# Self-attention's beginning reordered: Wo's low part in eight pieces behind the first rows, key factors before values, the first softmax before group 1's rotations

## The diff under test

GpSimd clears the keys first, waits for the first scaled rows, and then makes the low part of W_o in eight pieces instead of two halves; TensorE waits for them just before the first step. TensorE spreads the key factors of group 0 before it projects its values, and VectorE computes the factors after one turn instead of three. For group 1 the keys are projected, then come the scores of tile 0, then the queries and the square sums; ScalarE reads its queries after the exponentials, and VectorE and GpSimd do its first three turns and rotations after the softmax of tile 0.

```diff
 PLAIN = len(PLAIN_BANKS)
 CLEARS = 2
 SWAP_DMAS = 4
+WO_PIECES = 8
 POW_MEAN = 2048.0
 ROUTE_LINKS = 12
 
...
                     for j in range(4):
                         project_pair(ph, g, j)
                 else:
-                    project_gram(g)
-                    for j in range(KPAIR + 4):
-                        project_pair(ph, g, j)
+                    first_keys(g)
+                    first_queries(g)
+
+            def first_keys(g):
+                project_gram(g)
+                for j in range(KPAIR):
+                    project_pair(SELF, g, j)
+
+            def first_queries(g):
+                for j in range(KPAIR, KPAIR + 4):
+                    project_pair(SELF, g, j)
 
             def second_work(ph, g):
                 s = att[ph]
...
                     return
                 for j in range(4, 8):
                     project_pair(ph, g, KPAIR + j)
+                if type(g) is int and g == 0:
+                    spread_factors(0)
                 for i in range(GT):
                     project_v(g, KPAIR + NPAIR + i, i)
 
...
                 if ph == SELF:
                     square_sums(0)
                 second_work(ph, 0)
-                if ph == SELF:
-                    spread_factors(0)
+                transpose_rows(ph, 1)
+                if ph == CROSS:
+                    first_work(ph, 1)
+                    scores(ph, 0, 0, 0)
+                else:
+                    pe.wait_ge(att[SELF]["hT_hi"], 2)
+                    pe.wait_ge(att[SELF]["hT_lo"], 2)
+                    first_keys(1)
+                    scores(ph, 0, 0, 0)
+                    first_queries(1)
+                    square_sums(1)
                     pe.wait_ge(pr["hi_s"], 8)
-                    pe.wait_ge(pr["lo_wo"], 2)
-                transpose_rows(ph, 1)
-                first_work(ph, 1)
-                if ph == SELF:
-                    square_sums(1)
-                scores(ph, 0, 0, 0)
+                    pe.wait_ge(pr["lo_wo"], WO_PIECES)
                 for t in range(STEPS):
                     step(ph, 0, t)
                 with pe.Fori(1, PASSES - 1) as it:
...
                 work(ph, 0, 0, False)
                 work(ph, 0, 0, True)
                 rows_high(ph, 1)
-                work(ph, 1, 1, False)
                 group_of[0] = 0
+                if ph == CROSS:
+                    work(ph, 1, 1, False)
+                else:
+                    read_gram(1)
+                    for j in range(KPAIR):
+                        read_pair(ph, 1, 1, j)
                 for b in range(2):
                     exps(ph, 0, 0, b)
+                if ph == SELF:
+                    for j in range(KPAIR, KPAIR + 4):
+                        read_pair(ph, 1, 1, j)
                 for t in range(STEPS):
                     step(ph, 0, t)
                 with act.Fori(1, PASSES - 1) as it:
...
                     h_times_gram(0)
                     for j in range(KPAIR):
                         read_keys(0, 0, j)
-                    turn(0, 0, 0, range(3))
+                    turn(0, 0, 0, range(1))
                     scales(1, 1, 1)
-                    turn(0, 0, 0, range(3, ROTS))
+                    turn(0, 0, 0, range(1, ROTS))
                     k_scale(0, 0)
                     v_low(0, 0)
                     rows_low(ph, 1)
                     h_times_gram(1)
                     for j in range(KPAIR):
                         read_keys(1, 1, j)
-                    turn(1, 0, 1, range(3))
                 softmax_shift(ph, 0, 0)
                 softmax_sum(ph, 0, 0)
+                if ph == SELF:
+                    turn(1, 0, 1, range(3))
                 for t in range(STEPS):
                     step(ph, 0, t)
                 with dve.Fori(1, PASSES - 1) as it:
...
                     for g in range(2):
                         add_squares(g)
                         pool.wait_ge(att[SELF]["sq_added"], 2 * (g + 1))
-                        rotate(g, 0, g, range(3 if g else ROTS))
+                        if g == 0:
+                            rotate(0, 0, 0, range(ROTS))
                 normalise(ph, 0, 0)
+                if ph == SELF:
+                    rotate(1, 0, 1, range(3))
                 for t in range(STEPS):
                     step(ph, 0, t)
                 with pool.Fori(1, PASSES - 1) as it:
...
                     step(ph, PASSES - 1, t)
 
             attention(CROSS)
-            for i, half in enumerate(halves_of_heads):
-                pool.wait_ge(pr["hi_s"], 7 + i)
-                tt(W_o[:, half, 1, :], Wo_raw[:, half, :], W_o[:, half, 0, :], ALU.subtract).then_inc(pr["lo_wo"], 1)
-            pool.wait_ge(pr["lo_wo"], 2)
             pool.wait_ge(pr["lo_s"], 6)
             clear_keys()
+            pool.wait_ge(att[SELF]["norm_rows"], 1)
+            for i in range(WO_PIECES):
+                part = slice(i * H // WO_PIECES, (i + 1) * H // WO_PIECES)
+                pool.wait_ge(pr["hi_s"], 7 + i // (WO_PIECES // 2))
+                tt(W_o[:, part, 1, :], Wo_raw[:, part, :], W_o[:, part, 0, :], ALU.subtract).then_inc(pr["lo_wo"], 1)
+            pool.wait_ge(pr["lo_wo"], WO_PIECES)
             attention(SELF)
             pool.wait_ge(pr["hi_e"], 5)
             tt(W_d[:, 1], q_flat[1][:, 0:2048].rearrange("p (e c) -> p e c", e=E), W_d[:, 0], ALU.subtract
```

## The program it belongs to

```python
x = x + xattn(layernorm(x), ctx_1024, mask)   # 64 x 64 rows of 256; 16 heads of 128, 8 kv heads
x = x + ffn(layernorm(x))
def ffn(x):
    h = rmsnorm(x, ln1_w)
    q, k, v = rmsnorm(h @ wq, qnorm_w), rmsnorm(h @ wk, knorm_w), h @ wv   # 16, 4, 4 heads of 128
    q, k = rope(q), rope(k)                   # the first 64 of 128 elements
    x1 = x + softmax(causal(q @ k.T / sqrt(128))) @ v @ wo
    return x1 + moe(rmsnorm(x1, ln2_w))       # 8 experts, the top 2
```

## Baseline

| | us |
|---|---|
| median of 3 runs | 1856.57 (1851.9 to 1857.27) |
| profiled execution, its time | 1856.15 |
| profiled execution, span of the trace | 1854.2 |
| TensorE matmuls busy | 1741.6 (94%) |
| VectorE busy | 1282.4 (69%) |
| ScalarE busy | 736.6 (40%) |
| GpSimd busy | 642.0 (35%) |

### Its profile

How to read it: one execution, slowest core, us unless ns; L and a number is a source line. 1 busy time by engine, 2 the same in 40 slices (tenths; PEclk the granted TensorE clock), 3 DMA queues, 4 the chain that set the end, 5 groups by cost and what they waited for, 6 DMA issues and landing times.

```text
span 1854.2 us, 35354 instructions
## 1 busy us (share of the span) xinstructions
PE 1741.6 (94%) x12177; PEld 1568.6 (85%) x12177; DVE 1282.4 (69%) x3001; ACT 736.6 (40%) x1541; POOL 642.0 (35%) x497
## 2 busy tenths in 40 slices
PE   6799999999999976799999999999999988999998
PEld 5798898989889866799888888888988977887887
DVE  4466777767777785666666676666666666886776
ACT  4334343444434342344333434433334343444443
POOL 0111111111111124444444444444444405565665
PEclk8999999999999997899999999999999997999999
DMA  4000010101101041111111111111111131111100
GB/s 163 4 26 27 27 40 25 37 25 32 33 25 37 26 146 29 40 38 46 44 39 44 45 41 37 44 42 38 45 45 45 37 92 61 35 44 60 34 12 23
DMA packets 102355, 80.41 MB, mean 43 GB/s; under 512 B 9601, under 2 KB 100869, under 8 KB 101765
## 3 DMA queue, kind: packets, MB, share of 16 engines
q1 hardware_dynamic: 102276, 79.41, 14.9%
HBM read 41.62 MB, written 16.78 MB: 31 GB/s over the span
## 4 chain that ended last, share of the span: by engine, by line
PE 82%; DVE 10%; issue 3%; ACT 2%; DMA 1%; SPq 1%; POOL 1%; DVEq 0%; POOLq 0%; ACTq 0%
PE b_proj L487 28%; PE b_out L487 19%; PE b_score L487 18%; PE b_pv L487 10%; PE b_pv L713 3%; PE b_misc L487 2%; DVE keys L1435 2%; DVE U L1225 1%; PE b_misc L565 1%; DVE keys L1421 1%; DVE summed L1374 1%; DMA qT<-in_L_xattn_Wo_dram 1%; ACT prob L1016 1%; DVE qT L1606 1%; ACT k_sq L982 1%
## 5 line engine op out<-in xcount | busy, mean ns | idle before, releaser
L487 PE MATMUL b_proj<-hT,weights 128*128 128x256 f32 x3456 | 434.6, 285 | 13.9 <-DVE keys L1421 12.3
L487 PEld LDWEIGHTS b_proj<-hT,weights 128*128 128x128 f32 x3456 | 422.3, 193 | 16.9 <-issue 15.1
L487 PE MATMUL b_out<-weights,U 128*128 128x512 f32 (+1 forms) x2048 | 396.0, 346 | 3.3 <-DVE summed L1375 3.3
L487 PEld LDWEIGHTS b_out<-weights,U 128*128 128x128 f32 x2048 | 314.6, 190 | 75.8 <-issue 15.6
L1679 POOL TENSOR_TENSOR prob<-prob,sm 128x512 f32<-128x512 f32 x128 | 140.4, 1117 | 590.0 <-DVE sm L1345 394.0
L487 PEld LDWEIGHTS b_score<-keys,qT 128*128 128x128 f32 x2048 | 249.6, 193 | 4.6
L487 PE MATMUL b_score<-keys,qT 128*128 128x64 f32 (+1 forms) x2048 | 247.1, 274 | 0.0
L1225 DVE TENSOR_TENSOR U<-b_pv,U 128x512 fp32r<-128x512 f32 x256 | 164.5, 683 | 90.1 <-ACT U L919 89.6
L919 ACT ACTIVATE U<-b_pv 128x512 fp32r<-128x512 f32 x256 | 139.6, 595 | 209.9 <-PE b_pv L487 208.9
L919 ACT ACTIVATE qT<-b_proj,norm_w 128x256 f32<-128x256 f32 x256 | 107.4, 471 | 143.9 <-PE b_proj L487 143.9
L487 PE MATMUL b_pv<-PT,V 64*128 64x256 f32 (+1 forms) x1152 | 153.8, 338 | 8.0 <-DVE U L1225 4.3
(11 more groups left out here) (152 smaller groups left out, 2407.6 us busy)
## 6 DMA issues: line engine op xcount, KB each, us to landing
mask_rot<-qT SPq DMA_DIRECT2D x256, 64.0 KB, 2.0
xin<-in_x_dram SPq DMA_DIRECT2D x16, 256.0 KB, 2.8
res<-in_x_dram SPq DMA_DIRECT2D x16, 256.0 KB, 2.9
x_scratch<-summed SPq DMA_DIRECT2D x32, 128.0 KB, 2.1
y_scratch<-ln_out SPq DMA_DIRECT2D x32, 128.0 KB, 2.1
xin<-y_scratch SPq DMA_DIRECT2D x16, 256.0 KB, 2.7
res<-y_scratch SPq DMA_DIRECT2D x16, 256.0 KB, 2.8
mask_rot<-keys SPq DMA_DIRECT2D x64, 64.0 KB, 2.0
```

The source lines that it names most:

```text
L487: return nc.tensor.matmul(dst, lhsT, rhs, start=start, stop=stop, skip_group_check=True)
```

## Measured

The kernel now needs 0.8% less time.

The kernel after takes 1840.27 us (median of 6 runs, 1839.34 to 1841.68) against 1855.32 us (6 runs, 1851.9 to 1857.27) for the kernel before in the same comparison: a ratio of 0.992, 95% interval 0.991 to 0.993, or 15.05 us less.

The account below looks back on a forecast made before the run. No engine was taken as full in self-attention's first 80 us, where a chain through TensorE, VectorE, GpSimd and DMA decides; TensorE limits afterwards. -6 + 0.5 - 4 = -9.5 us gave 1847 us, range 1840 to 1853.

Parts of the forecast that it names:

- the subtraction's move: Start of self-attention: GpSimd's subtraction for Wo placed behind the first rows no longer stretches their statistics; -6 us in all.
- the earlier key factors: Group 0's factors before its values: nothing gained, and the second turn also waits for the statistics; +0.5 us.
- the earlier first softmax: Tile 0's scores and softmax ahead of group 1's queries, square sums and turns; -4 us after about half is given back.
- 1 us kept by the clearing of the keys: First rows' statistics: the clearing now lands on them and keeps perhaps 1 us; TensorE's transposes some 8 us earlier.
- the give-back of 3.5 us: Behind the first rows: four or so VectorE operations on TensorE's path each lose up to a piece, say 3.5 us.
- The clock: TensorE behind the first rows: a shorter pause should leave its clock up and give about 1.5 us.
- The gain of the scores: Tile 0's scores on TensorE: moved ahead of four query pairs and the square sums, about 8 us.
- the give-back: Group 1's late turns, behind the softmax: the third needs a swap that waits for GpSimd; about half given back.

## Review

### Why the prediction was right in direction and range, and too small

A fall of 9.5 us to 1847, between 1840 and 1853, was forecast; the time fell by 15.05 us to 1840.27, only 0.27 us inside the range. All three parts acted by the mechanism named, but one of the costs put into the sum did not exist. The forecast split the change into the subtraction's move (-6 us), the earlier key factors (+0.5) and the earlier first softmax (-4).

**The main cause is the place of GpSimd's subtraction for Wo.** Put back where it was, with the rest of the change kept, the kernel takes 1852.25 us in two halves and 1852.2 us in eight pieces: 11.0 of the 15.05 us are gone. Before the change the subtraction ran beside the statistics of the first rows, and two VectorE operations on two numbers per partition took 4.12 and 4.42 us; after it they take 0.16 us each, and TensorE's first transposes start at 690.46 us in place of 699.71. The forecast said 8 us earlier, with 1 us kept by the clearing of the keys, which took the subtraction's place; it was 9.25. Before the change the clearing had itself held a third of these operations for 1.83 us, which the forecast did not count. After the change the same operation took 0.45 us, 0.3 us more than the others: it came just before the first of two clearings of 1.8 us ended. That it met so little of the clearing is a matter of timing that the forecast had not worked out.

**The step that failed is the give-back of 3.5 us.** It was argued that the eight pieces would hold some four VectorE operations behind the first rows for up to a piece each. They held none: the low part of the rows and the product of the rows with their Gram rows (it serves the square sums) took 0.69 us each, the four readings of the keys 2.81 us together, as ever. Two halves of 4.5 us in the new place did not hold them either (1841.62 us). These operations take one input from PSUM, the memory in which this kernel's matmuls leave their results. The statistics' operations that were held have their inputs in SBUF, the memory of its other tiles on the chip. Beside a half of 4.5 us, the product with the Gram rows took 0.69 us; with its other input taken from SBUF as well, and nothing else moved on VectorE, it took 4.09. The Trainium skill (SBUF — State Buffer, Who interferes with whom) says the same: a VectorE instruction with two SBUF inputs contends with a GpSimd instruction that reads SBUF, and one with at most one SBUF input outside the two-port modes does not. The traces agree, by 4.09 against 0.69 us. So where the inputs lie should have been read from each line ahead of counting collisions.

**Eight pieces were not what helped.** Eight pieces in the old place gave 1852.2 us, no better than two halves there: a chain of dependent VectorE operations met one piece after another and was held 0.87 to 1.2 us eight times.

**The clock.** 1.5 us was forecast for a TensorE whose clock stays up behind a shorter pause. The first four transposes took 0.63 us in place of 1.09. The rest varied between executions: the first queries came 9.44 us behind the transposes before the change and 8.95 us in the profiled execution after it (granted clock 0.69 from 694.4 to 698.7 us). They came 7.44 to 7.45 us behind in three further traces with the subtraction in its new place: with the two halves, with the first softmax put back, and with the key factors put back. In these the same 24 key products took 3.04 us in place of 4.17. That is a gain of 0.5 us in the profiled execution after the change and of 2 us in those three, on either side of the 1.5 us forecast.

**The earlier key factors cost, as forecast.** Group 1's transposes lost 1.53 us against the first queries, where 0.5 was forecast. With the factors put back behind the values the loss fell by 1.0 us: VectorE's second turn stands behind the statistics, and GpSimd's second rotation waited 3.88 us for it, which delays the next swaps and the key scaling. In the whole time (1838.58 us without this part) the cost is not shown: in the traces step 1 comes at the same moment with and without it (773.31 and 773.38 us), and the 2.0 us difference arises behind it.

**The earlier softmax gained more than forecast.** With it undone the kernel takes 1848.3 us in the median, 7 to 8 us more, where 4 was forecast (the executions spread from 1844.84 to 1851.71 us); the stretches of the two traces give 6.78 us. The gain of the scores was sized well (8.71 us against 8), and the give-back was if anything too small: 5.47 us against 4, by the mechanism named. Group 1's third turn waits 5.16 us for a swap, holds up VectorE's low part of the probabilities and the next softmax, then ScalarE's reading of the queries, and TensorE waits 5.30 us for that before the values. What the sum left out are three smaller gains, 3.54 us together (1.29 + 1.59 + 0.66): no turn stands ahead of the first softmax any more, and step 0's products ran faster behind shorter pauses of TensorE (the first sixteen score products 1.95 us in place of 2.44, the first output products 3.10 in place of 4.62). Against that, the values behind the new pause of 5.30 us took 4.61 us in place of 2.91.

So the sum by stretches is -9.25 - 0.49 + 1.53 - 6.78 = -14.99 us at step 1. Forecast for the same four stretches were -8 for the first rows, +3.5 - 1.5 behind them for the pieces and the clock, +0.5 for the factors and -4 for the softmax: the largest miss is the 3.5 us that were never lost, the next the 2.8 us more from the softmax. TensorE, the limit from step 1 on, carries the gain to the end: the last store comes 15.50 us earlier.

### What to carry to other kernels

The tiny operations that took microseconds in this profile were waiting inside the engine. Where that is seen, look at what GpSimd runs at that moment, and whether the operation takes its inputs from SBUF alone. Move the long GpSimd work next to VectorE operations that read PSUM; cutting it into pieces beside a dependent chain gained nothing here (1852.2 against 1852.25 us). When work is moved ahead on one engine, follow what then stands last in the order of each other engine, as here a turn that waited for a swap took back most of what the scores had gained.

### What the runs showed of the hardware that was not expected

- Whether VectorE waits for a tensor-by-tensor operation that GpSimd is already running goes by where the inputs lie, not by how long the GpSimd operation is: beside halves of 4.5 us, 0.69 us with one input in PSUM and 4.09 us with both in SBUF. A `TENSOR_SCALAR` with its one tensor in SBUF was held as well, 1.20 us beside the eight pieces in the old place. Where VectorE began first, GpSimd was the one held: a turn at 752.48 in the kernel after, with both inputs in SBUF, kept its 0.69 us, and GpSimd's product, begun 0.04 us later, took 1.81 us in place of the 1.28 of the one before it (748.52).
- GpSimd's clearing of memory holds other operations than its subtraction does. With eight pieces in the old place, a tensor-by-tensor operation with both inputs in SBUF took 0.16 us beside it, while the two that scale the rows by one number per partition took 3.06 us together, against 0.62 in the kernel after. The Trainium skill (SBUF — State Buffer, Who interferes with whom) states that two SBUF inputs do not contend with a GpSimd instruction that only writes, and that `tensor_scalar` can enter a two-port mode and then contends; these figures agree with both.
- TensorE's granted clock after the same pause of 1.52 us was not the same in each execution: the 24 key products took 4.17 us in the kernel after (clock 0.69, a mean over its two levels) and 3.04 us with the two halves (1.00, the upper level, 2.4 GHz).
